# Router logits turned in 32x32 blocks by VectorE, and the last attention group's extra key in one matmul per four heads

### What does this kernel compute?

```python
pos = positions(tokens)                      # distance to the last separator, 1 for padding
h = take(weights, pos)                       # [128, 128, 256]
h = h + attention(layernorm(h))              # 16 heads of 16, over axis 0
x = layernorm(h).reshape(-1, 256)
scores = softmax(x @ router_w)               # router_w is [256, 8]
topk_w, topk_idx = top_k(scores, 6)
f_all = (silu(x @ w_gate[e]) * (x @ w_up[e])) @ w_down[e]      # for each of 8 experts
y = sum(topk_w * f_all[topk_idx]) + (silu(x @ ws_gate) * (x @ ws_up)) @ ws_down
out = h + y
```

### What does the change do?

The router's logits stay in PSUM until VectorE turns them in 32x32 blocks into `turned_sb`, four instructions of 32 partitions and three blocks each, and adds the two halves from there. ScalarE's copy (`logits_out`) and TensorE's transposes (`route_back`) are gone. In the last attention group the four heads of a unit come first, as one accumulation group, and one matmul of 64 output columns then adds the extra key to all four.

```diff
+        turned_sb = part(region, 5904, CT, 32)
-        logits_t = special[:, 0:C]
@@ TensorE
                 elif i == 1:
-                    after(pe, r_step, c)
+                    after(pe, turned, 4 * c)
...
-            def route_back(c, par):
-                after_alone(pe, logits_sb, c + 1)
-                o = front_bank(c, par, 6)
-                for t in range(CT):
-                    last = nc.tensor.transpose(o[:, C + t * 16:C + (t + 1) * 16], logits_t[:, t * P:(t + 1) * P], ident[0:16, 0:16])
-                last.then_inc(logits_ps, 1)
...
                         whole = g < NG - 1
-                        last = mm(o, ET[:, h, :], cv[:, g % 2, :, h * HD:(h + 1) * HD], start=True, stop=whole)
-                        if not whole:
-                            last = mm(o[:, GB - 1, :], ETk, Vdiag[:, h * HD:(h + 1) * HD], start=False, stop=True)
+                        last = mm(o, ET[:, h, :], cv[:, g % 2, :, h * HD:(h + 1) * HD], start=whole or i == 0, stop=whole or i == 3,
+                                  skip_group_check=not whole)
+                    if g == NG - 1:
+                        o = bank[4 + u % 2].rearrange("p (h b d) -> p h b d", h=4, b=GB)[:, :, GB - 1, :]
+                        last = mm(o, ETk, Vdiag[:, 4 * q * HD:4 * (q + 1) * HD].rearrange("p (h d) -> p h d", h=4),
+                                  start=False, stop=True, skip_group_check=True)
                     last.then_inc(unit_ps, 1)
...
                     gate(c, par, 2 * p)
-                    if p == 0:
-                        route_back(c, par)
                     up(c, par, 2 * p)
@@ ScalarE
-            def logits_out(c, par):
-                after(act, router_ps, c + 1)
-                A(logits_t, front_bank(c, par, 6)[0:2 * E, 0:C], ACT.Copy).then_inc(logits_sb, 1)
...
-            act.wait_ge(tr_out, K * len(BATCHES))
-            logits_out(0, 0)
...
-                if not last:
-                    logits_out(c + 1, 1 - par)
@@ VectorE
             def softmax_in(c, par):
-                after(dve, logits_ps, c + 1)
-                ps = front_bank(c, par, 6)[:, C:C + CT * 16].rearrange("p (t a e) -> p t a e", a=2, e=E)
-                V.tensor_copy(L[0], ps[:, :, 1, :]).then_inc(r_order, 1)
-                after(dve, r_order, R * c + 1)
-                V.tensor_tensor(L[1], ps[:, :, 0, :], L[0], ALU.add).then_inc(r_step, 1)
+                after(dve, router_ps, c + 1)
+                logits = front_bank(c, par, 6)[0:32, 0:C].rearrange("e (t j r) -> e t j r", t=CT, j=4)
+                for j in range(4):
+                    V.transpose(turned_sb[32 * j:32 * (j + 1), :, :], logits[:, :, j, :]).then_inc(turned, 1)
+                after(dve, turned, 4 * (c + 1))
+                V.tensor_tensor(L[1], turned_sb[:, :, 0:E], turned_sb[:, :, E:2 * E], ALU.add).then_inc(r_step, 1)
                 after(dve, r_step, c + 1)
```

More of the change, by code:

```diff
@@ L293, in tower @@
         xn_done, xT_ps, xhi_done, xlo_done = sem("xn_done"), sem("xT_ps"), sem("xhi_done"), sem("xlo_done")
-        router_ps, logits_sb, logits_ps, lmax_done, tanh_done, weight_done = (
-            sem(n) for n in ("router_ps", "logits_sb", "logits_ps", "lmax_done", "tanh_done", "weight_done"))
+        router_ps, turned, lmax_done, tanh_done, weight_done = (
+            sem(n) for n in ("router_ps", "turned", "lmax_done", "tanh_done", "weight_done"))
         r_step, r_order = sem("r_step"), sem("r_order")
@@ L981, in _ @@
             G = [cmp[:, i, :].rearrange("p (t i j) -> p t i j", i=E, j=E) for i in range(2)]
-            R = 11
+            R = 10
             def softmax_in(c, par):
-                after(dve, logits_ps, c + 1)
-                ps = front_bank(c, par, 6)[:, C:C + CT * 16].rearrange("p (t a e) -> p t a e", a=2, e=E)
-                V.tensor_copy(L[0], ps[:, :, 1, :]).then_inc(r_order, 1)
-                after(dve, r_order, R * c + 1)
-                V.tensor_tensor(L[1], ps[:, :, 0, :], L[0], ALU.add).then_inc(r_step, 1)
+                after(dve, router_ps, c + 1)
[4 more added lines that the diff above has]
+                V.tensor_tensor(L[1], turned_sb[:, :, 0:E], turned_sb[:, :, E:2 * E], ALU.add).then_inc(r_step, 1)
                 after(dve, r_step, c + 1)
                 V.tensor_reduce(lmax, L[1], axis=AX.X, op=ALU.max).then_inc(r_order, 1)
-                after(dve, r_order, R * c + 2)
+                after(dve, r_order, R * c + 1)
                 V.tensor_tensor(L[2], L[1], lmax.unsqueeze(2).to_broadcast([P, CT, E]), ALU.subtract).then_inc(lmax_done, 1)
@@ L1000, in softmax_out @@
                 V.tensor_tensor(G[0], other, mine, ALU.is_equal).then_inc(r_order, 1)
-                after(dve, r_order, R * c + 3)
+                after(dve, r_order, R * c + 2)
                 V.tensor_tensor(G[0], G[0], tri.unsqueeze(1).to_broadcast([P, CT, E, E]), ALU.mult)
                 V.tensor_tensor(G[1], other, mine, ALU.is_gt).then_inc(r_order, 1)
+                after(dve, r_order, R * c + 3)
+                V.tensor_tensor(G[0], G[0], G[1], ALU.add).then_inc(r_order, 1)
                 after(dve, r_order, R * c + 4)
-                V.tensor_tensor(G[0], G[0], G[1], ALU.add).then_inc(r_order, 1)
-                after(dve, r_order, R * c + 5)
                 V.tensor_reduce(L[4], G[0], axis=AX.X, op=ALU.add).then_inc(r_order, 1)
@@ L1010, in softmax_out @@
                 V.tensor_scalar(L[5], L[3], -1.0, 1.0, ALU.mult, ALU.add).then_inc(r_order, 1)
+                after(dve, r_order, R * c + 6)
+                V.reciprocal(L[5], L[5]).then_inc(r_order, 1)
                 after(dve, r_order, R * c + 7)
-                V.reciprocal(L[5], L[5]).then_inc(r_order, 1)
+                V.scalar_tensor_tensor(L[3], L[3], 1.0, L[5], ALU.add, ALU.mult).then_inc(r_order, 1)
                 after(dve, r_order, R * c + 8)
-                V.scalar_tensor_tensor(L[3], L[3], 1.0, L[5], ALU.add, ALU.mult).then_inc(r_order, 1)
+                V.tensor_reduce(lsum, L[3], axis=AX.X, op=ALU.add).then_inc(r_order, 1)
                 after(dve, r_order, R * c + 9)
-                V.tensor_reduce(lsum, L[3], axis=AX.X, op=ALU.add).then_inc(r_order, 1)
-                after(dve, r_order, R * c + 10)
                 V.reciprocal(lrec, lsum)
                 V.scalar_tensor_tensor(L[5], L[4], TOP - 0.5, L[3], ALU.is_lt, ALU.mult).then_inc(r_order, 1)
-                after(dve, r_order, R * c + 11)
+                after(dve, r_order, R * c + 10)
                 V.tensor_tensor(weight[:, par], L[5], lrec.unsqueeze(2).to_broadcast([P, CT, E]), ALU.mult).then_inc(weight_done, 1)
```

### Where does the old version spend its time?

One profiled execution on the slowest core, in us unless ns is written; L12 is line 12 of the kernel. 1 busy time (PEld: TensorE's weight loads), 2 busy tenths in 40 slices (PEclk: granted clock), 3 DMA queues, 4 the chain that ended last, 5 costly groups with the idle time before them and its releaser, 6 DMA issues.

```text
span 942.8 us, 17991 instructions
## 1 busy us (share of the span) xinstructions
PE 910.9 (97%) x6380; PEld 884.5 (94%) x6380; DVE 690.0 (73%) x1671; ACT 340.2 (36%) x742; POOL 566.1 (60%) x602
## 2 busy tenths in 40 slices
PE   4999999999999999999999999999999999999993
PEld 4899988999999999999999999999999999999993
DVE  6576646787787787787787787787787787787772
ACT  3745624333333333333333323323323323323330
POOL 6597515466665665665665665665666666665542
PEclk9799999999999999999999999999999999999997
DMA  8900001012212212222212212212212212212212
GB/s 317 332 2 17 1 1 35 12 45 82 77 46 80 72 52 79 68 56 79 68 57 79 69 57 79 69 56 79 68 54 82 67 54 83 68 51 83 70 41 83
DMA packets 32060, 67.67 MB, mean 72 GB/s; under 512 B 4674, under 2 KB 22468, under 8 KB 31716
## 3 DMA queue, kind: packets, MB, share of 16 engines
q1 hardware_dynamic: 22516, 40.69, 11.6%
q0 software_dynamic: 9456, 25.83, 10.5%
HBM read 32.29 MB, written 34.21 MB: 71 GB/s over the span
## 4 chain that ended last, share of the span: by engine, by line
PE 95%; DVE 2%; DMA 1%; POOL 1%; issue 1%; ACT 0%; POOLq 0%; SPq 0%; DVEq 0%
PE psum L509 26%; PE psum L510 26%; PE psum L511 26%; PE psum L609 6%; PE psum L496 3%; PE psum L541 1%; PE psum L551 1%; DMA region<-in_w_qk 1%; PE psum L553 1%; PE psum L483 1%; PE psum L561 1%; PE psum L421 1%; PE psum L464 1%; PE psum L611 1%; PE psum L470 0%
## 5 line engine op out<-in xcount | busy, mean ns | idle before, releaser
L1176 POOL TENSOR_TENSOR hid_lo<-region,hid_hi 128x384 fp32r<-128x384 f32 x220 | 226.9, 1031 | 242.4 <-ACT hid_hi L782 241.9
L509 PE MATMUL psum<-xT_hi,wgu_hi 128*128 128x384 f32 x880 | 297.9, 338 | 0.0
L510 PE MATMUL psum<-xT_lo,wgu_hi 128*128 128x384 f32 x880 | 295.2, 335 | 0.0
L511 PE MATMUL psum<-xT_hi,wgu_lo 128*128 128x384 f32 x880 | 295.1, 335 | 0.0
L782 ACT ACTIVATE hid_hi<-region 128x384 fp32r<-128x384 f32 x220 | 115.6, 526 | 401.7 <-DVE region L1029 401.7
L509 PE MATMUL psum<-wdn_hi,hid_hi 128*128 128x256 f32 x660 | 190.8, 289 | 2.3 <-POOL hid_lo L1176 1.2
L511 PE MATMUL psum<-wdn_hi,hid_lo 128*128 128x256 f32 x660 | 185.8, 281 | 0.0
L510 PE MATMUL psum<-wdn_lo,hid_hi 128*128 128x256 f32 x660 | 185.6, 281 | 0.0
L509 PEld LDWEIGHTS psum<-xT_hi,wgu_hi 128*128 128x128 f32 x880 | 165.7, 188 | 0.9 <-ACT ctxT L748 0.3
L510 PEld LDWEIGHTS psum<-xT_lo,wgu_hi 128*128 128x128 f32 x880 | 165.7, 188 | 0.0
L511 PEld LDWEIGHTS psum<-xT_hi,wgu_lo 128*128 128x128 f32 x880 | 165.2, 188 | 0.0
(11 more groups left out here) (162 smaller groups left out, 1071.1 us busy)
## 6 DMA issues: line engine op xcount, KB each, us to landing
out<-region SPq DMA_DIRECT2D x20, 768.0 KB, 3.5
compact_rows<-keep SPq DMA_DIRECT2D x1, 8448.0 KB, 30.7
compact_rows<-region SPq DMA_DIRECT2D x22, 256.0 KB, 2.2
ctxT<-in_w_ffn SPq DMA_DIRECT2D x1, 4104.0 KB, 16.1
compact_rows<-region SPq DMA_DIRECT2D x22, 128.0 KB, 1.7
region<-compact_rows,out_idx POOLq DMA_INDIRECT x128, 3.3
region<-biased_rows,table_idx POOLq DMA_INDIRECT x66, 2.7
region<-in_w_qk SPq DMA_DIRECT2D x1, 1024.0 KB, 7.6
```

The costliest lines, as they stand in the source:

```text
L509: mm(o, lhs[0], rhs[0], start=start, stop=False)
L510: mm(o, lhs[0], rhs[1], start=False, stop=False)
L511: return mm(o, lhs[1], rhs[0], start=False, stop=stop)
L1176: G.tensor_tensor(hid_lo[:, slot, :], hid[:, j % 2, :], hid_hi[:, slot, :].bitcast(F32), ALU.subtract).then_inc(hlo_done, 1)
```

### What were the times without the change?

| | before |
|---|---|
| time, median of 3 runs | 944.72 us (942.32 to 946.48) |
| profiled execution, its own time | 944.85 us |
| span in the trace | 942.8 us |
| mean granted clock of TensorE | 0.986 |
| TensorE matmul, busy | 910.9 us (97%) |
| VectorE, busy | 690.0 us (73%) |
| ScalarE, busy | 340.2 us (36%) |
| GpSimd, busy | 566.1 us (60%) |
| share of TensorE in the chain that ended last | 95% |

### Faster or slower?

New time over old: 0.9891, so faster.

| | before | after |
|---|---|---|
| time, median of 4 runs each | 944.67 us | 934.28 us (933.52 to 934.79) |
| ratio after / before, 95% interval | | 0.9891 (0.9868 to 0.9914) |
| profiled execution, its own time | 944.85 us | 934.01 us |
| span in the trace | 942.8 us | 932.0 us |
| TensorE matmul, busy | 910.9 us (97%) | 899.4 us (97%) |

The kernel became faster by 10.4 us, 1.1%, where 16.2 were forecast; the time lies 0.8 us above the end of the stated range. The two halves can be told apart in the traces by the router's second pair of matmuls, L553, which ends each chunk's front part: its first record starts at 145.5 us before and at 139.3 after, its last at 890.9 and 880.5.

What follows compares the result with a forecast made beforehand. TensorE was taken to bound the kernel at both changed places; 944.7 - 10.3 (router transposes) - 6.0 (last attention group) = 928.4 us. Predicted 928.5 us, range 925 to 933.5.

Steps and rivals of the forecast that it cites:

- Direction: Whole kernel: faster by over 0.5% at chance 0.94, within 0.5% at 0.03, slower at 0.03.
- The last attention group: Four units with one wide matmul each: a unit falls from 2.92 to 1.4 us, saving 6.0 us; VectorE should keep up.
- The transposes between gate and up: Router, each of 22 chunks: without TensorE's three transposes and their wait, 0.47 us goes per chunk, 10.3 us in all.
- The step that failed: Both changed places: TensorE work removed comes off the time; VectorE has room, idling about 8 us of a 35 us chunk.
- the four turns started 0.43 us earlier: Router: turns start earlier, no longer waiting for ScalarE's copy and TensorE's transposes; no size given.
- The turns' own cost: VectorE, each chunk: four turns at a few tenths of a us each, costing about 1 us per chunk.
- The way to a slower kernel: Turns out of PSUM take 2.3 us each, lengthening each chunk by 0.75 us, to 955 us; slower had chance 0.03.

### Why was the prediction right in direction and too large?

The main cause of the size: the change takes 0.48 us of TensorE out of each chunk, and in 20 of the 22 chunks TensorE then loses 0.24 us at one place to a new wait for VectorE. The kernel went from 944.67 to 934.28 us, where 928.5 were forecast, with a range that ended at 933.5, so the measured time lies outside it. When the changed kernel's softmax was shortened by three operations, its ranking of equal scores, the wait went and the time was 928.13 us; when VectorE kept all its work and only did the first hidden product of a chunk (silu of gate times up, which TensorE's down products need) ahead of the turns, it was 929.52 us.

- Direction: faster, as forecast. TensorE bounds the kernel, and work taken from it shortened the time.
- The last attention group, forecast at 6.0 us: confirmed. A unit of four heads took 1.41 us in place of 2.92, and the chunks' first gate product started at 139.72 us in place of 145.85, 6.1 us earlier. VectorE kept up there.
- The transposes between gate and up, forecast at 0.47 us a chunk: right for that place. The two steps across it took 0.35 us in place of 0.83.
- The step that failed: "So an instruction taken from TensorE comes off the time, and VectorE has room", with VectorE's room read from its idle share, about 8 us of a 35 us chunk. From one router to the next a chunk fell from 35.55 to 35.32 us, 0.23 us, half of what was taken out. Over 21 chunks 4.2 us came where 9.9 were counted. Of the missing 5.7 us, the new wait is 20 x 0.24 = 4.8. Two chunks lost another 0.28 us each in a gap at the next chunk's transposes, whose cause isn't shown; it stayed when the hidden product went first, and was gone with the shorter softmax.
- What the idle share hid: the second down product of a chunk writes a bank that the previous chunk's last add has to free, and VectorE runs that add behind the whole softmax. Before, the add was 0.21 us ahead of need. TensorE then came 0.48 us earlier and the add only 0.10 us earlier. TensorE could not start that product until 0.17 us after its turn, and lost 0.24. The idle 8 us lay elsewhere in the chunk; no idle time stood between the second hidden product and that add.
- Why the add didn't move along: the four turns started 0.43 us earlier in the chunk than the copy had, as forecast, but they ran while GpSimd's subtraction ctx_lo (the low half of the next chunk's attention output) was under way. It was then the operation after the turns that ended only behind ctx_lo, and two more stood between it and the hidden product; before, the last of the chain was the one held. So the hidden product came 0.38 us later after the start of the chunk, and behind it GpSimd's gather 0.41 us later. GpSimd's next subtraction, hid_lo (the low half of the second hidden product), had its input 0.48 us earlier than before, but now stood behind the gather and started no earlier. The softmax's add of two 128x192 tiles ended only after that hid_lo and took 1.44 us in place of 1.06. With the gather issued later it took 1.05 us and this wait was gone, but the gathers then met others and a new wait of 0.55 us made the time 944.70 us.
- The turns' own cost, forecast at a few tenths of a microsecond each: confirmed, 0.27 us; VectorE's busy time grew by 22.3 us, 1.0 us a chunk, as forecast. Running all four twice made the kernel only 2.3 us slower, and with the turns in place the shorter softmax gave the full saving, so neither the turns' length nor their reading of PSUM is the cause.
- The way to a slower kernel, by turns out of PSUM of 2.3 us each, did not occur.

In the changed kernel the softmax's add, which takes 0.36 us where GpSimd isn't at work on hid_lo, took 1.44 us and ended 0.23 us after hid_lo. The Trainium skill, page "SBUF — State Buffer", section "SBUF: two separate sides", says that VectorE operations with two SBUF inputs and GpSimd operations that read SBUF take an exclusive lock on a shared pair of ports, so that one blocks for the other's whole instruction. The trace agrees on the blocking. The same section of the Trainium skill says that whichever starts first gets the pair; here the held record starts 0.19 us before GpSimd's and still ends after it. It starts while the record of the gather directly ahead of hid_lo is still running, and GpSimd's recorded starts are rough, so the order isn't settled by these records.

### What carries over to other kernels?

When the bounding engine gets shorter, ask for each of its waits by how much its releaser was early, not how idle the other engine is on average: here 0.21 us of slack at one bank decided over 0.48 us of saving in nearly every chunk, and half of the saving was lost. An engine that shows 100% busy can still be waiting; compare the distances between starts, place by place, with those of the kernel before. Where the new wait comes from the order of work on another engine, a reordering can give it back without leaving work out, as it did here.

### What did the runs show of the hardware?

- VectorE's turn of three 32x32 blocks of 32-bit data out of PSUM took 0.27 us, four in a row 1.18 us, also while GpSimd was working on SBUF; the next operation, on SBUF tiles, took 0.58 us under GpSimd's ctx_lo and 0.18 us when the doubled turns pushed it behind.
- One VectorE operation per softmax was long and ended 0.04 to 0.23 us behind GpSimd's hid_lo in each of these kernels, whichever stood there: an add of two 128x192 tiles (1.44 us), a scalar operation on 128x24 (1.30 in place of 0.17), a scalar-tensor-tensor on 128x24 (1.12 in place of 0.18). Where hid_lo's record began first, the operation was shorter: 1.05 or 1.06 us for the add. A gather alone on GpSimd held nothing of the kind: two operations on 128x192 tiles that began earlier in the record of the gather took their usual 0.36 and 0.35 us.
- TensorE's wait of 0.17 us for the add cost 0.24, as the first matmul after it also took a longer step, 0.19 in place of 0.12 us.
